# Cross-attention with image tokens: queries sent from SBUF to SBUF, keys stored once, shift rows sent ahead of the last keys

### What does this kernel compute?

```python
q = _split_heads(hidden_states @ w_q, HEADS)
k = _split_heads(text @ w_k, HEADS)
v = _split_heads(text @ w_v, HEADS)
out_text = _merge_heads(_sdpa(q, k, v))
k_ip = _split_heads(ip_h @ w_k_ip, HEADS)
v_ip = _split_heads(ip_h @ w_v_ip, HEADS)
out_ip = _merge_heads(_sdpa(q, k_ip, v_ip, mask=mask_ip))
out = (out_text + IP_SCALE * out_ip) @ w_out + b_out + residual
```

### Which lines change?

- Queries no longer go through DRAM. The columns of `wq` are permuted on the host so that each chunk m of the projection holds four pairs (the last, two), head and dimension on the partitions; eight transfers a batch (three for each of chunks 0 and 1, two for chunk 2) copy 1 KB pieces from `q_h`, `q_l`, `q_3` to the rows of `qs`. The copy into `q_h` of the next batch waits until chunks 0 and 1 have landed.
- Keys are stored once (high and low; before, high twice), two batches in a transfer, and read back in three transfers for each half and part (12 a batch, before 4).
- `wq` loses its padding (320 columns instead of 384).
- SP's order in a step: queries of chunk 0 after four pairs of `score_b`, keys' first part after six, chunk 1 after eight, chunk 2 after ten, then the shift rows, then the keys' second part. Before, both of the second parts went ahead of the shift rows.

```diff
+def query_order():
+    return [DH * (2 * (4 * m + j) + ab) + d
+            for m in range(XC) for ab in range(2) for d in range(DH) for j in range(4 if m < 2 else 2)]
...
-        k_dram = nc.dram_tensor("k_dram", (B, 2, 3, DH, 4, XC, KEYS), F32, kind="Internal").ap()
-        q_dram = nc.dram_tensor("q_dram", (2, 2, 3, DH, 4, XC, S), F32, kind="Internal").ap()
+        k_dram = nc.dram_tensor("k_dram", (B, 2, 2, DH, 4, XC, KEYS), F32, kind="Internal").ap()
...
-        q_h, q_l = (sb(n, [P, XC, S], F32R) for n in ("q_h", "q_l"))
+        q_h, q_l = (sb(n, [P, 2, S], F32R) for n in ("q_h", "q_l"))
+        q_3 = [sb(f"q_3{n}", [P, S], F32R) for n in range(2)]
...
             def keys(c, k, part):
+                sp.wait_ge(k_stored[c // 2], 64)
                 for ab in range(2):
-                    rows = slice(3 * DH * ab, 3 * DH * (ab + 1))
-                    sp.dma_start(pairs_of(ks[k][rows, ab], part),
-                                 rows_of(k_dram[c, ab].rearrange("b d j m n -> (b d) j m n"), part)
-                                 ).then_inc(ks_in[part], 16)
-
-            def store_queries(c, k):
...
-            def queries(c, k, part):
-                sp.wait_ge(q_stored, 16 * 4 * (c + 1))
-                sp.dma_start(pairs_of(qs[k][0:STACK], part),
-                             rows_of(q_dram[k].rearrange("a b d j m n -> (a b d) j m n"), part)).then_inc(qs_in[part], 16)
+                    for block, n in enumerate((0, 0, 1)):
+                        r = 2 * DH * block + DH * ab
+                        sp.dma_start(pairs_of(ks[k][r:r + DH, ab], part), rows_of(k_dram[c, ab, n], part)
+                                     ).then_inc(ks_in[part], 16)
+
+            def queries(c, k, m):
+                n = 2 * c + 1 + m // 2
+                sp.wait_ge(qh_done, n)
+                sp.wait_ge(ql_done, n)
+                def rows(at, src):
+                    pairs = slice(4 * m, min(4 * m + 4, PAIRS))
+                    sp.dma_start(qs[k][at, pairs, :].rearrange("r a n -> r (a n)").bitcast(F32), src.bitcast(F32)
+                                 ).then_inc(qs_in[m], 16)
+                if m < 2:
+                    rows(slice(0, 32), q_h[:, m])
+                    rows(slice(32, 64), q_l[:, m])
+                    rows(slice(64, STACK), q_h[:, m])
+                else:
+                    rows(slice(0, 64), q_3[c % 2][:])
+                    rows(slice(64, STACK), q_3[c % 2][0:64])
+
+            def store_keys(n):
+                two = slice(2 * n, 2 * n + 2)
+                for hl, tile in enumerate((kc_h, kc_l)):
+                    for ab in range(2):
+                        src = tile[64 * ab:64 * ab + 64, two].rearrange("p b m n -> p b (m n)").bitcast(F32)
+                        dst = k_dram[two, ab, hl].rearrange("b d j m n -> (d j) b (m n)")
+                        sp.dma_start(dst, src).then_inc(k_stored[n], 16)
...
             def step(b, k):
-                stores = storing.get(b, ())
-                if exists(b + 2):
-                    store_queries(b + 2, k)
                 if exists(b + 4):
                     load_x(b + 4)
...
-                if stores:
-                    store_keys(stores[0])
                 if exists(b + 2):
-                    sp.wait_ge(k_stored[b + 2], 64)
+                    sp.wait_ge(b_ready, PAIRS * b + 4)
+                    queries(b + 2, k, 0)
                     sp.wait_ge(b_ready, PAIRS * b + EARLY)
                     keys(b + 2, k, 0)
-                    queries(b + 2, k, 0)
                 residual(b)
-                if stores[1:]:
-                    store_keys(stores[1])
                 if b < 2:
+                    store_keys(2 + b)
                     load_vr(b + 1)
+                if exists(b + 2):
+                    sp.wait_ge(b_ready, PAIRS * b + 8)
+                    queries(b + 2, k, 1)
                 if exists(b - 1):
                     store(b - 1)
                 if exists(b + 2):
                     sp.wait_ge(b_ready, PAIRS * (b + 1))
-                    keys(b + 2, k, 1)
-                    queries(b + 2, k, 1)
+                    queries(b + 2, k, 2)
                 if exists(b + 1):
                     shifts(b + 1, 1 - k)
+                if exists(b + 2):
+                    keys(b + 2, k, 1)
...
             def high_q(c, part):
...
+                    if c:
+                        act.wait_ge(qs_in[0], 48 * c)
+                        act.wait_ge(qs_in[1], 48 * c)
+                    copy(q_h[:], spare[0].rearrange("p (m n) -> p m n", m=2)).then_inc(qh_done, 1)
...
+    wq = wq[:, query_order()]
```

More of the change, by code:

```diff
@@ L129, in build @@
         vt = vt_more[0:TEXT].rearrange("p (b n) -> p b n", b=B)
-        wq_raw = vt_more[:, 0:XC * DP].rearrange("p (j n) -> p j n", j=XC)
+        wq_raw = vt_more[:, 0:XC * D].rearrange("p (j n) -> p j n", j=XC)
         wv_raw = vt_more[:, XC * DP:XC * DP + CC * D].rearrange("p (j n) -> p j n", j=CC)
@@ L142, in build @@
         key_w_flat = key_w[:].rearrange("p s n -> p (s n)")
-        wq_h, wq_l = (sb(n, [P, XC, DP], F32R) for n in ("wq_h", "wq_l"))
+        wq_h, wq_l = (sb(n, [P, XC, D], F32R) for n in ("wq_h", "wq_l"))
         wv_h, wv_l = (sb(n, [P, CC, D], F32R) for n in ("wv_h", "wv_l"))
@@ L204, in build @@
         vr_in = [sem(f"vr_in{n}") for n in range(3)]
-        ks_in, qs_in = ([sem(f"{n}{part}") for part in range(2)] for n in ("ks_in", "qs_in"))
+        ks_in = [sem(f"ks_in{part}") for part in range(2)]
+        qs_in = [sem(f"qs_in{m}") for m in range(XC)]
         high, low = sem("high"), sem("low")
@@ L209, in build @@
         k_ready, ik_ready, kh_done, kl_done = (sem(n) for n in ("k_ready", "ik_ready", "kh_done", "kl_done"))
-        k_stored = [sem(f"k_stored{n}") for n in range(B)]
+        k_stored = [sem(f"k_stored{n}") for n in range(B // 2)]
         vipn_ready, vipn_done, vipn_stored = (sem(n) for n in ("vipn_ready", "vipn_done", "vipn_stored"))
         xh_done, xl_done = sem("xh_done"), sem("xl_done")
-        q_ready, qh_done, ql_done, q_stored = (sem(n) for n in ("q_ready", "qh_done", "ql_done", "q_stored"))
+        q_ready, qh_done, ql_done = (sem(n) for n in ("q_ready", "qh_done", "ql_done"))
         va_ready, va_done = sem("va_ready"), sem("va_done")
@@ L311, in keys @@
             def keys(c, k, part):
+                sp.wait_ge(k_stored[c // 2], 64)
                 for ab in range(2):
-                    rows = slice(3 * DH * ab, 3 * DH * (ab + 1))
-                    sp.dma_start(pairs_of(ks[k][rows, ab], part),
-                                 rows_of(k_dram[c, ab].rearrange("b d j m n -> (b d) j m n"), part)
-                                 ).then_inc(ks_in[part], 16)
-            def store_queries(c, k):
[L319 to L323, removed]
-                    for ab in range(2):
-                        src = tile[64 * ab:64 * ab + 64].rearrange("p m n -> p (m n)").bitcast(F32)
-                        dst = q_dram[k, ab, blocks].rearrange("b d j m n -> (d j) b (m n)")
-                        sp.dma_start(dst, src.unsqueeze(1).to_broadcast(list(dst.shape))).then_inc(q_stored, 16)
@@ L360, in load_vr, with shifts @@
                                  ).then_inc(vr_in[part], 16)
-            storing = {0: (3, 4), 1: (5, 6), 2: (7,)}
+            def shifts(c, k):
+                for r, done, rows in ((STACK, sh_done, shift_h), (STACK + 2, sl_done, shift_l)):
+                    sp.wait_ge(done, c + 1)
+                    sp.dma_start(qs[k][r:r + 2, :, :].bitcast(F32), rows.bitcast(F32)).then_inc(shift_in, 16)
             def step(b, k):
-                stores = storing.get(b, ())
-                if exists(b + 2):
-                    store_queries(b + 2, k)
                 if exists(b + 4):
@@ L402, in _ @@
             sp.dma_start(bias[:], b_out.partition_broadcast(P)).then_inc(bias_in, 16)
-            store_queries(0, 0)
+            for m in range(XC):
+                queries(0, 0, m)
             load_x(2)
-            for part in range(2):
-                queries(0, 0, part)
             sp.wait_ge(kh_done, 4)
@@ L409, in _ @@
             store_keys(0)
-            store_keys(1)
             sp.wait_ge(zeroed, 2)
-            sp.wait_ge(k_stored[0], 64)
             for part in range(2):
@@ L418, in _ @@
                          ks[0][STACK:STACK + SHIFT].rearrange("r s a n -> r (s a n)").bitcast(F32)).then_inc(marks_in, 16)
-            store_queries(1, 1)
+            for part in range(2):
+                sp.wait_ge(ks_in[part], 96)
+                keys(1, 1, part)
             load_x(3)
[L421 to L424, removed]
             sp.wait_ge(vipn_done, 1)
-            for part in range(2):
-                sp.wait_ge(qs_in[part], 16)
-                queries(1, 1, part)
             sp.dma_start(vip_dram.rearrange("k b n -> (k b) n"), vipn[:]).then_inc(vipn_stored, 16)
-            store_keys(2)
+            for m in range(XC):
```

(51 more changed lines are left out.)

### Where does the old version spend its time?

The page is one execution under the profiler, slowest core; times in us unless marked ns, Lnnn a source line. Parts: engine busy times, 40 slices in busy tenths (PEclk is TensorE's granted clock), DMA queues, the critical chain, the costliest instruction groups (busy, mean ns, idle before and its releaser), DMA issues.

```text
span 217.8 us, 3990 instructions
## 1 busy us (share of the span) xinstructions
PE 181.1 (83%) x1416; PEld 156.0 (72%) x1416; DVE 133.9 (61%) x316; ACT 111.1 (51%) x218; POOL 65.0 (30%) x65
## 2 busy tenths in 40 slices
PE   0699999899899609997399999989999929996893
PEld 0598999699767508867396987778688629856663
DVE  0598378965585262568056688587687663766252
ACT  3769063312675234465145576475646624575640
POOL 5111621301304480025400480273251053045020
PEclk9999999999999975899769999999999985999999
DMA  6999888799678996499939569947928680012011
GB/s 210 375 417 364 232 238 219 203 250 248 161 243 227 269 264 228 118 279 194 304 113 245 151 171 253 250 92 207 302 62 225 160 249 2 5 64 64 3 60 60
DMA packets 21658, 42.40 MB, mean 195 GB/s; under 512 B 2564, under 2 KB 12932, under 8 KB 21636
## 3 DMA queue, kind: packets, MB, share of 16 engines
q1 hardware_dynamic: 21596, 42.12, 67.6%
q10 hardware_dynamic: 44, 0.04, 0.1%
HBM read 25.22 MB, written 16.56 MB: 192 GB/s over the span
## 4 chain that ended last, share of the span: by engine, by line
PE 47%; DMA 15%; SPq 13%; DVE 11%; issue 7%; ACT 5%; POOL 1%; DVEq 0%; POOLq 0%
PE spare L442 13%; PE a_bank L518 7%; DMA qs<-shift 7%; PE b_bank L545 6%; PE t_banks L572 6%; SPq L339 4%; DMA key_w<-shift 4%; DMA raw<-wk_ip 4%; PE t_banks L442 4%; DVE negmax L1014 2%; SPq L358 2%; PE b_bank L442 2%; SPq L314 2%; PE t_banks L599 1%; DVE late L1081 1%
## 5 line engine op out<-in xcount | busy, mean ns | idle before, releaser
L1014 DVE TENSOR_REDUCE negmax<-a_bank 128x4 f32<-128x448 f32 x80 | 49.6, 619 | 24.5 <-PE a_bank L518 23.9
L825 ACT ACTIVATE raw<-b_bank 112x512 f32<-112x512 f32 x76 | 42.6, 596 | 37.6 <-PE b_bank L545 37.3
L1213 POOL TENSOR_TENSOR xb<-late,bias 128x640 f32<-128x640 f32 x8 | 12.4, 1554 | 72.4 <-DMA late<-x 61.7
L545 PE MATMUL b_bank<-qs,ks 100*112 100x256 f32 x80 | 17.5, 313 | 8.6 <-DMA qs<-shift 8.5
L545 PE MATMUL b_bank<-key_w 100*112 100x256 f32 x72 | 15.1, 308 | 8.8 <-DMA key_w<-shift 8.8
L442 PE MATMUL spare<-wo_h,ctx_hl 128*128 128x320 f32 x80 | 21.2, 334 | 1.3 <-DVE pip L955 1.2
L572 PE MATMUL t_banks<-raw,vt 112*32 112x256 f32 x312 | 21.9, 390 | 0.0
L518 PE MATMUL a_bank<-key_w 96*128 96x240 f32 x80 | 17.6, 313 | 3.6 <-DVE ips L1017 2.1
L545 PEld LDWEIGHTS b_bank<-qs,ks 100*112 100x112 f32 x80 | 13.1, 203 | 9.2 <-DMA qs<-shift 9.0
L518 PE MATMUL a_bank<-ks,qs 96*128 96x240 f32 x80 | 16.6, 305 | 3.4 <-DVE ips L1017 2.0
L442 PE MATMUL spare<-x_l,wq_h 128*128 128x256 f32 x72 | 19.2, 282 | 0.0
(11 more groups left out here) (134 smaller groups left out, 412.4 us busy)
## 6 DMA issues: line engine op xcount, KB each, us to landing
q_dram<-q_h SPq DMA_DIRECT2D x16, 384.0 KB, 4.6
x_raw<-xT SPq DMA_DIRECT2D x8, 384.0 KB, 5.2
q_dram<-q_l SPq DMA_DIRECT2D x16, 192.0 KB, 4.7
k_dram<-late SPq DMA_DIRECT2D x16, 180.0 KB, 4.2
late<-x SPq DMA_DIRECT2D x8, 320.0 KB, 5.1
qs<-q_dram SPq DMA_DIRECT2D x4, 576.0 KB, 4.9
key_w<-q_dram SPq DMA_DIRECT2D x4, 576.0 KB, 6.3
out<-late SPq DMA_DIRECT2D x7, 320.0 KB, 4.7
```

The lines of the kernel that those rows point to most:

```text
L545: mm = pe.matmul(banks[p % len(banks)][0:TEXT, S * ab:S * ab + S], ks[k][0:STACK + SHIFT, ab, p, 0:TEXT], qs[k][0:STACK + SHIFT, p, :], st ...
L825: nc.scalar.activation(probs[:, p, :], b_banks(b)[p % len(b_banks(b))][0:TEXT, :], ACT.Exp, scale=SCALE).then_inc(p_done, 1)
L1014: nc.vector.tensor_reduce(negmax[:, t, :, 2 * g:2 * g + 2].rearrange("p a q -> p q a"), s[:, :, 0:TEXT].rearrange("p (q a) n -> p q a n", ...
L1213: nc.gpsimd.tensor_tensor(xb[:], x_res[:], bias[:].unsqueeze(1).to_broadcast([P, QT, D]), ALU.add).then_inc(xb_done, 1)
```

### What were the times without the change?

| | before |
|---|---|
| time, median of 3 (lowest to highest) | 219.31 us (217.88 to 220.48) |
| profiled execution | 219.98 us, span 217.8 us |
| PE matmul / weight load busy | 181.1 us (83%) / 156.0 us (72%) |
| VectorE / ScalarE / GpSimd busy | 133.9 / 111.1 / 65.0 us |
| DMA | 42.40 MB, SP's queue 67.6% of 16 engines |
| chain that ended last | PE 47%, DMA 15%, SP's queue 13%, DVE 11%, issue 7%, ACT 5% |

### Did it help?

New time over old: 1.018, so slower.

The changed kernel took 223.47 us (median of 4, 223.29 to 223.82), the kernel before 219.89 us beside it: a ratio of 1.018 (95% interval 1.011 to 1.025). It is slower by some 1.8%, where 212 us was forecast. Ratios here compare only the fast executions of the two kernels (one more than 1.5% above the fastest of its kernel is left out), so a ratio need not be the quotient of the medians.

The account below looks back on a forecast made before the run. PE's waits for the shift rows (17.3 us) were taken as the bound. Step 0 (0.9, or about 2), step 1 (2.3), step 5 (2.5), clock (0.5) and start (a few tenths) were summed to 7.5 us: 212 us, range 207 to 217.

Parts of the forecast that it names:

- What bounds the kernel there: Before the second scores: PE waits 17.3 us for the shift rows, through SP's backlog and the rows' flight.
- The flight, put at 3.5 us: Shift rows in steps 0, 1 and 5: flights of 6.60, 8.59 and 5.75 us fall to 3.5 us.
- the gains forecast there: Steps 0 and 1: shorter flight less longer SP list gains 0.9 us (perhaps about 2) and 2.3 us.
- Issues, 2.2 and 2.8 us more: SP ahead of the rows: 23 transfers instead of 19 in step 0, 19 instead of 14 in step 1.
- The start, a few tenths gained: Start of the kernel: the smaller weight gains a few tenths of a us.
- Step 5, 2.5 us: Step 5: with no SP backlog there, the change gains about 2.5 us.
- The sum, 7.5 us: Whole kernel: all gains together come to 7.5 us, giving 212 us.
- the larger figure for step 0, about 2 us: Step 0: gain of about 2 us instead of 0.9 if the lighter queue spares SP its long issues.
- The half us to be given back by the clock: After PE's holes: shorter holes give back part of the half clock, an estimated 0.5 us.
- The counter-case: Every step: 24 or so SP transfers, 1 us per 1 KB-piece transfer; rows late, query-tile copies wait; 224 us; slower: 0.08.

### Why was the prediction wrong?

The main cause: in the first two steps the shift rows (the row maxima that PE's next second scores wait for) land late because the loads of image values, a few transfers ahead of them, drain slowly from the queue, and in the changed kernel these loads start later and drain more slowly still. The loads went out at 73.95 and 99.00 us instead of 71.32 and 93.79, and PE got the shift rows 3.5 and 6.1 us later than before (85.01 and 112.69 us instead of 81.48 and 106.57). With only those loads cut to an eighth of their rows, in the same list of transfers (most image values are then left out of the computation), the flight of the shift rows was 2.50 and 2.40 us instead of 5.6 and 7.1, and the changed kernel took 0.974 of the time of the kernel before instead of 1.018.

The single packets in the traces, which the views do not list, show the drain: the loads are 128 packets of 3,840 bytes in step 0 and 128 of 5,120 in step 1. In the kernel before these ran from 73.1 to 77.9 and from 96.0 to 102.7 us, in the changed kernel from 75.7 to 81.9 and from 100.8 to 108.3. Their ends moved by 4.0 and 5.6 us, the landing of the rows by 3.5 and 6.1.

PE's start of the second scores (us). The columns are the kernel before, the changed kernel, and the changed kernel with one thing more: a second pair of query tiles, so that ScalarE does not wait for the transfers of the batch before; the key stores and image loads of steps 0 and 1 sent behind the shift rows; the image loads cut to 8 of 64 partitions.

| start of | before | changed | second pair of query tiles | stores and image loads late | image loads small |
|---|---|---|---|---|---|
| batch 0 | 57.62 | 59.85 | 59.53 | 60.06 | 58.62 |
| batch 1 | 81.48 | 85.01 | 83.92 | 80.23 | 80.35 |
| batch 2 | 106.57 | 112.69 | 111.46 | 99.71 | 100.91 |
| batch 3 | 126.73 | 132.15 | 131.87 | 121.83 | 120.82 |
| batch 7 | 197.38 | 201.29 | 199.95 | 192.46 | 189.12 |
| span | 217.8 | 221.5 | 220.2 | 212.7 | 209.3 |

Point by point:

- **What bounds the kernel there: right.** That PE waits for the shift rows, and that SP's list and their flight make the wait, held: PE stood 14.3 us for them in the changed kernel, 17.3 us before.
- **The flight, put at 3.5 us: the step that failed.** I took the long flights of before for the time of the second parts of keys and queries right ahead of the rows. With both of them moved behind, in the kernel before, PE in step 0 still went on only 8.5 us after the rows were sent (72.07 to 80.57). The larger part came from the image loads a few transfers further ahead, which the change leaves in the list: with those cut in the kernel before, its flight in step 0 fell from 6.6 to about 4.0 us (one execution), and the last rows, with nothing ahead of them, take 2.5 us. From the issue of those loads to the landing of the rows it took 10 to 12 us in step 0 and 13 to 15 us in step 1, in four kernels that sent the rows at quite different times: 10.2 and 12.8 before, 11.1 and 13.7 after, 11.9 and 14.7 with the second pair of tiles, 12.3 and 13.9 with the keys' second part put back ahead of the rows. With the new order alone, in the kernel before, it was 9.8 us in step 0. With flights of 5.6 us in step 0 (from the end of the first issue, 79.4 us, to 85.0) and 7.1 us in step 1, the gains forecast there (6.6 - 3.5 - 2.2 and 8.6 - 3.5 - 2.8 us) become losses of 1.2 and 1.3 us. Step 0 did lose 1.3 us; step 1 lost 2.6, of which the next point has the rest.
- **Issues, 2.2 and 2.8 us more: about right in size, incomplete.** That SP's longer list would cost this much was nearly so. In step 0 the list was 1.6 us longer (from the load of x to the rows, 15.2 us instead of 13.7), in step 1 from the keys' wait to the rows 11.5 instead of 8.3 us, 3.2 us more; there it also started 0.8 us later behind the start of the batch (8.2 instead of 7.4 us). Missed was that the list of step 0 starts 3.1 us late (63.49 instead of 60.42 us): ScalarE stood 4.8 us for queries still being read out of its tile, so the x split and SP's load of x came late. That start is part of why the image loads go out late, but not enough by itself: with a second pair of tiles SP loaded x at 60.88 us, and the time stayed at 1.017 of that before.
- **The start, a few tenths gained: wrong.** The smaller weight was to shorten the way to step 0; PE began step 0 2.2 us later instead (59.85 and 57.62 us), behind the same wait of ScalarE. The second pair of tiles won back only 0.3 us of it (59.53), for PE then waited 1.5 us for the first shift rows; what delayed these was not looked into.
- **Step 5, 2.5 us: right in mechanism, too large.** With no image load in the queue, taking the keys' second part from ahead of the rows brought the flight from 5.75 to 2.56 us. The step gained 1.6 us (PE idled 2.62 instead of 4.26 us), because SP's list was longer.
- **The sum, 7.5 us.** It holds the larger figure for step 0, about 2 us; with the 0.9 us worked out for it the terms add up to some 6.5 us. The half us to be given back by the clock did not come: the mean granted clock of the traced execution fell from 0.945 to 0.912.
- **The counter-case, SP filling every step at 1 us for each transfer of 1 KB pieces, 224 us: near the measured time by luck.** These transfers took SP some 0.6 us each, and steps 2 to 4 did not get longer. Only its last part came true: ScalarE's copies into the query tiles waited 20.5 us. SP filled the steps only without the new order: with the keys' second part put back ahead of the rows, the chain of steps 2 to 5 ran through SP's issues, and the kernel took 1.065 of the time before. The order itself is a gain: alone, in the kernel before, it gave 0.974. So the rest of the change (queries in eight transfers, keys in twelve) cost some 4.5% on top of it (1.018 over 0.974); with the old order it cost 6.5%.

By the Trainium skill (DMA: Bandwidth & Descriptors, "Why a DMA increments its semaphore by 16 and not by 1"), a transfer from this queue runs on the largest number of engines up to 16 that divides the slowest dimension of both sides, and takes the lowest-numbered ones. By that rule the image loads (64 partitions from a source of 8 by 8) would run on 8 engines, and the shift rows (2 partitions) on two of the same 8, behind them. The traces agree on eight: while the image loads drain, their packets fill the time of 8.0 and 8.1 of 16 engines in the changed kernel (78 to 80 us). That the shift rows stand on two of the same eight fits the flights, but the packets do not name their engines, so no run here shows it.

Open: whether the image loads cost the changed kernel more than the kernel before is read from one execution each. Cutting them shortened the span by 12.2 us in the changed kernel (221.5 to 209.3) and by 5.0 us in the one before (217.8 to 212.8; the time of that execution, 214.52 us, is 3.5 us under the median of the kernel before beside it, and no ratio follows); the difference of 7.2 us is more than the 3.7 us that the change cost. Why they drain more slowly in the changed kernel (6.2 instead of 4.8 us in step 0) was not tried; the queries' 1 KB pieces run beside them there. Moving the image loads alone behind the shift rows was not tried either; together with the key stores that gave 0.982, and one flight of 5 us stayed, with no image load near.

### What carries over to other kernels?

A small transfer that everything waits for can have the flight of what its queue still has to drain, and that need not be the transfer right ahead of it: here 5.6 and 7.1 us behind image loads, 2.5 and 2.4 us with those cut. Compare where it lands with the issue of each larger load before it, and cut or move that one first. Fewer bytes (31.40 instead of 42.40 MB) did not make this kernel faster; where SP's in-order list had no slack, the number of transfers counted (1.065 with six more ahead of the rows). A transfer that reads a tile directly holds that tile until it has landed, so what refills it inherits the queue's delay: ScalarE's waits of 20.5 us.

### What did the hardware show that I had not expected?

A long stretch at half clock began at a short hole in PE. In the kernel after, PE idled 1.98 us ahead of 59.85 us; the granted clock was then 0.50 (1.2 of 2.4 GHz) until about 73 us, while PE was busy nearly throughout, and PE ended step 0's work at 80.7 us instead of 74.1. In the kernel before, with no hole above 0.83 us there, the clock stayed at 1.00. The length of the hole does not decide it: with the new order alone in that kernel the longest hole there was 0.83 us too, and the clock fell all the same. Stretches of the kernel after (us; busy us of PE, PEld, DVE, ACT, POOL with counts; granted clock, DMA share, GB/s):

```profile
62.00:64.00 2.00, 2.00 (x10) 1.83 (x10) 1.50 (x5) 0.96 (x2) 1.46 (x1) 0.50 0.00 0
...
70.00:72.00 2.00, 2.00 (x14) 1.31 (x17) 1.84 (x5) 1.19 (x2) 1.84 (x3) 0.50 0.43 101
...
74.00:76.00 2.00, 2.00 (x21) 1.92 (x18) 1.05 (x3) 1.23 (x4) 1.85 (x2) 1.00 0.87 271
```

and of the kernel before:

```profile
62.00:64.00 2.00, 2.00 (x24) 1.24 (x16) 1.11 (x4) 1.52 (x3) 0.00 (x0) 1.00 0.81 254
```

and of the kernel before with the new order alone:

```profile
62.00:64.00 2.00, 2.00 (x15) 1.36 (x17) 1.44 (x4) 1.20 (x2) 0.00 (x0) 0.50 0.77 245
```

By itself it did not set the end of step 0, because the shift rows landed later still (85.01 us). Nor did it hold SP's list, which ran from the load of x at 63.49 us to the rows without a pause. But with PE busy until 80.7 us, step 0 could have ended at most 0.8 us earlier than before (81.48), whatever the flight: with small image loads, and such a stretch too, batch 1 began at 80.35 us.
